# Sorting tokens by expert with one-hot products instead of a scattered copy, and writing finished rows straight to the output

## The chip, the core and the metric

The kernel runs on one core of a Trainium2 chip: TensorE (PE, with its weight loads PEld), VectorE (DVE), ScalarE (ACT), GpSimd (POOL) and SyncE (SP), whose queue issues most DMAs; 16 DMA engines move the data. The metric is the device time in microseconds of one execution, as the median of several runs. It is 482.02 us before the change (481.67 to 482.78 over three runs).

## The reference

Four batches of 1024 tokens with 256 features pass a gated cross-attention (16 heads of 16, 154 keys) and then a gated mixture of 8 experts, where each token goes to the one expert that its router prefers:

```
x = x + tanh(g_xattn[0]) * xattn(layernorm(x), ctx_1024, w_q, w_k, w_v, w_o)
x = x + tanh(g_ffn[0]) * ffn(layernorm(x), router_w, router_b, expert_w, expert_b)

def ffn(x, router_w, router_b, expert_w, expert_b):
    logits = einsum('bsd,ed->bse', x, router_w) + router_b
    probs = softmax(logits, axis=-1)
    weights, top1 = max(probs, axis=-1), argmax(probs, axis=-1)
    y_all = einsum('bsd,eod->bseo', x, expert_w) + expert_b
    return take_along_axis(y_all, top1) * weights      # one expert's row per token
```

All is float32.

## The kernel before

Each engine runs one list of steps. The tables PE_STEPS, ACT_STEPS, DVE_STEPS, POOL_STEPS and SP_STEPS say at which step of its engine each piece of work stands ("weigh" number 31 at step 517 of PE, say), BANKS gives each PE step its PSUM bank, and semaphores between the pieces do the waiting. An engine never passes a piece whose data is late.

**Attention.** The unit is half a batch (512 tokens). Rows are loaded (`x_load`), normalised (`stats1`, `apply1`), turned (`x_turn`) and multiplied (`query`). `rough` products with their `maxima` on DVE give the row maxima; exact scores (`score`, `exp`) are then weighed with the values (`weigh`, 8 per batch, 32 in all, numbers 0 to 31, each copied out by `pv_copy` on ACT). Denominators go through small DMAs (`den_load`, `merge`, `rec_store`, `rec_load`), `norm` divides, `project` and `residual` give the new rows in `x1`.

**Routing.** For each half `stats2`, `pow2` (POOL) and `apply2` normalise again into `xn2`, `x2_turn` and `logits` follow, and `route` makes `oh`, one row of 8 with a one at the chosen expert. For each group of tokens, `rank` on PE counts them per expert and `place` on DVE turns this into a destination row `idx` per token: the experts' tokens stand one after the other, each expert's share padded to whole tiles of 128 rows. A group of n tiles of tokens therefore has n + 7 sorted tiles. There are five groups: batches 0, 1 and 2 with 15 sorted tiles each, and the two halves of batch 3 with 11 each, 67 in all.

**Experts.** `scatter` (POOL, an indirect DMA per 128 tokens) writes the rows of `xn2` to a sorted DRAM area that zero_fill cleared at the start, `sorted_load` (SP) reads up to four sorted tiles, and for each pair of tiles `s_turn` (PE), `s_copy` (ACT), `expert` (PE, with the weights that register `tile_e` picks), `e_copy` (DVE) follow. `sorted_store` (SP) writes them to a second area, `gather` (POOL) brings each token's row back in token order when all of the group are stored, `combine` (DVE) multiplies by the router's weight and adds `x1`, and `out_store` (SP) writes 512 rows.

## Time and profile before

| | before |
|---|---|
| median of 3 runs | 482.02 us |
| the profiled execution's own time | 482.91 us |
| its span in the profile | 481.2 us |
| granted TensorE clock, mean | 0.903 |
| PE busy | 377.4 us (78%) |
| DVE busy | 286.6 us (60%) |
| ACT busy | 175.4 us (36%) |
| POOL busy | 124.9 us (26%) |
| DMA | 67.70 MB, mean 141 GB/s |

The 1.7 us between the span and the profiled execution's time lie outside the profile. Shares are averages over the whole span, over stages with different limits.

### The profile page before, as it was taken

How to read it: one execution, taken by the hardware profiler on the slowest of the kernel's cores; microseconds unless marked ns; L12 is line 12 of the kernel's file. 1: busy time of each engine (PE TensorE's matmuls, PEld its weight loads, DVE VectorE, ACT ScalarE, POOL GpSimd, SP SyncE). 2: the span in 40 equal slices, each digit the busy share in tenths (PEclk: the TensorE clock that was granted, in tenths of full speed). 3: DMA queues.
4: the chain of work that ended last, by engine and by line, in shares of the span. 5: the costliest groups of instructions: out<-in, count | busy, mean ns of one | idle time of the engine just before them, and what ended most of it. 6: DMA issues, size and time to landing. Idle time of an engine off the chain costs nothing.

```text
span 481.2 us, 6932 instructions
## 1 busy us (share of the span) xinstructions
PE 377.4 (78%) x1884; PEld 217.8 (45%) x1884; DVE 286.6 (60%) x771; ACT 175.4 (36%) x384; POOL 124.9 (26%) x167
## 2 busy tenths in 40 slices
PE   1697669786994896979799958995999899894760
PEld 1664333232542552456555335462444367673550
DVE  5989998473961374777255656374695445544221
ACT  2363026653664354432153413721545441210100
POOL 8721040201201201700002760010600700363203
PEclk9999789998998797988799997998897999989695
DMA  7399949694187184479402569939452355557542
GB/s 229 110 297 295 152 138 122 104 124 108 37 117 72 57 97 50 140 197 142 129 1 77 165 198 146 283 104 132 116 196 63 109 155 169 165 167 252 171 153 87
DMA packets 57007, 67.70 MB, mean 141 GB/s; under 512 B 9612, under 2 KB 49292, under 8 KB 56460
## 3 DMA queue, kind: packets, MB, share of 16 engines
q1 hardware_dynamic: 53900, 58.88, 55.9%
q0 software_dynamic: 3072, 8.39, 5.6%
q8 instruction: 18, 0.29, 0.3%
q14 instruction: 17, 0.14, 0.1%
HBM read 29.36 MB, written 20.84 MB: 104 GB/s over the span
## 4 chain that ended last, share of the span: by engine, by line
PE 36%; DMA 22%; DVE 13%; SPq 11%; issue 9%; POOL 6%; ACT 3%; POOLq 0%; ACTq 0%; DVEq 0%
PE bank L766 7%; PE bank L705 6%; DVE mx L978 5%; DMA den_pack<-pv 5%; PE bank L693 4%; SPq L467 4%; PE bank L691 4%; DMA rec_rows<-rec_pack 3%; DMA rec_row<-rec_rows 3%; PE bank L642 3%; DMA xn<-in_x 3%; SPq L459 3%; PE bank L675 3%; SPq L491 2%; DMA qstack<-nmT 2%
## 5 line engine op out<-in xcount | busy, mean ns | idle before, releaser
L978 DVE TENSOR_REDUCE mx<-bank 128x3 f32<-128x462 f32 (+1 forms) x192 | 98.9, 576 | 20.3 <-PE bank L652 20.1
L808 ACT ACTIVATE probs<-bank 128x512 f32<-128x512 f32 x160 | 85.1, 612 | 41.2 <-PE bank L675 40.6
L766 PE MATMUL bank<-ewT,xsT 128*128 x268 | 74.6, 411 | 9.0 <-ACT xsT L908 7.6
L652 PE MATMUL bank<-kblock,qp 128*128 128x462 bf16 (+1 forms) x192 | 51.1, 364 | 13.8 <-issue 5.4
L766 PEld LDWEIGHTS bank<-ewT,xsT 128*128 128x128 f32 x268 | 49.9, 205 | 24.9 <-issue 15.5
L1115 DVE COPY xs<-bank 128x512 f32<-128x512 f32 (+1 forms) x36 | 23.1, 651 | 52.1 <-PE bank L768 52.1
L908 ACT COPY xsT<-bank 128x512 f32<-128x512 f32 (+1 forms) x36 | 19.7, 561 | 85.4 <-PE bank L753 85.2
L675 PE MATMUL bank<-qstack,kstack 97*128 97x512 bf16 x128 | 42.1, 398 | 5.9 <-DMA qstack<-nmT 5.8
L1215 POOL DMA_INDIRECT sorted_rows<-xn,idx x28 | 27.7, 991 | 64.1 <-DVE tile_e L1108 33.8
L1196 POOL TENSOR_TENSOR qp<-rq,qp 128x512 bf16<-128x512 f32 x16 | 19.7, 1242 | 95.0 <-ACT qp L874 95.0
L705 PE MATMUL bank<-wT,attnT 128*128 128x256 f32 x128 | 34.0, 425 | 7.1 <-DVE attnT L1033 6.8
L691 PE MATMUL bank<-probs,vals 128*32 128x512 f32 x256 | 35.7, 632 | 3.1 <-ACT probs L808 2.1
L693 PE MATMUL bank<-probs,vrem 128*128 128x512 f32 x64 | 37.9, 675 | 0.0
L815 ACT COPY pv<-bank 128x512 f32<-128x512 f32 x32 | 18.7, 586 | 51.9 <-PE bank L693 51.9
L652 PEld LDWEIGHTS bank<-kblock,qp 128*128 128x128 bf16 x192 | 19.1, 103 | 37.0 <-issue 28.1
L1230 POOL DMA_INDIRECT xn<-expert_rows,idx x28 | 27.1, 970 | 29.4 <-DMA expert_rows<-xs 21.9
L753 PE MATMUL bank<-ident,xs 128*128 128x128 f32 x134 | 21.9, 295 | 15.9 <-DMA xs<-sorted_rows_half 7.9
L642 PE MATMUL bank<-xnT,wT 128*128 128x512 f32 x64 | 33.3, 651 | 0.0
L705 PEld LDWEIGHTS bank<-wT,attnT 128*128 128x128 f32 x128 | 26.9, 215 | 14.3 <-DVE attnT L1033 9.8
L1201 POOL TENSOR_TENSOR rs<-ve,neg_half 128x4 f32<-128x4 f32 x8 | 8.7, 1084 | 76.1 <-DVE ve L933 76.0
L1122 DVE SCALAR_TENSOR_TENSOR xn<-xn,wt,shared_b 128x256 f32<-128x256 f32 x32 | 16.6, 582 | 16.2 <-DMA xn<-expert_rows_half,idx 9.9
L753 PEld LDWEIGHTS bank<-ident,xs 128*128 128x128 f32 x134 | 16.2, 151 | 22.0 <-DMA xs<-sorted_rows_half 8.3
(132 smaller groups left out, 482.4 us busy)
## 6 DMA issues: line engine op xcount, KB each, us to landing
qstack<-qp SPq DMA_DIRECT2D x48, 256.0 KB, 9.6
xs<-sorted_rows SPq DMA_DIRECT2D x11, 512.0 KB, 5.0
expert_rows<-xs SPq DMA_DIRECT2D x11, 512.0 KB, 3.7
xn<-in_x SPq DMA_DIRECT2D x8, 512.0 KB, 5.7
shared_b<-in_x SPq DMA_DIRECT2D x4, 1024.0 KB, 11.3
rec_row<-rec_rows SPq DMA_DIRECT2D x16, 256.0 KB
out<-xn SPq DMA_DIRECT2D x8, 512.0 KB, 2.9
xs<-in_L_ffn_expert_w SPq DMA_DIRECT2D x2, 1024.0 KB, 9.9
```

What stands on the lines that cost most here:

```text
L642: mm = pe.matmul(F[:, :], wT[:, 2, kc, c * P:(c + 1) * P], xnT[:, kc, part(hf)], start=kc == 0, stop=kc == C - 1)
L652: pe.matmul(F[:, 0:(hi - lo) * KV], qp[0][:, c, t * P:(t + 1) * P], kblock[:, c, lo:hi, :], start=True, stop=True).then_inc(made["rough"], 1)
L675: mm = pe.matmul(F[:, :], kstack[:, b % 2, slot(h0 + k), 0:P], qstack[:, slot(h0 + k), part(hf)], start=True, stop=True)
L691: pe.matmul(F[32 * j:32 * j + 32, :], vals[:, b % 2, pr, par, j, :], probs[:, g % 2, j, :], start=True, stop=False, skip_group_check=True)
L693: pe.matmul(F[:, :], vrem[:, b % 2, pr, par, :, :], probs[:, g % 2, 4, :], start=False, stop=True, skip_group_check=True).then_inc(made["w ...
L705: mm = pe.matmul(F[:, i * D:(i + 1) * D], attnT[:, pr, t * P:(t + 1) * P], wT[:, 3, pr, :], start=pr == 0, stop=pr == 1)
L753: mm = pe.transpose(F[:, (q * C + c) * P:(q * C + c + 1) * P], xs[:, m % RING * SC + lo % SC + q, c * P:(c + 1) * P], ident[:, :])
L766: pe.matmul(F[:, q * D:(q + 1) * D], xsT[:, j % 2, q, kc * P:(kc + 1) * P], ewT[:, bass.ds(e, 1), kc, :], start=kc == 0, stop=False)
L808: act.activation(probs[:, g % 2, k, :], F[:, :], ACT.Exp, scale=SCALE).then_inc(probs_done, 1)
L978: dve.tensor_reduce(mx[:, t, :].rearrange("p (h c) -> p h c", c=C)[:, lo:hi, c], F[:, 0:(hi - lo) * KV].rearrange("p (h k) -> p h k", k=KV ...
L1215: pool.indirect_dma_start(out=sorted_room[room], out_offset=bass.IndirectOffsetOnAxis(ap=idx[:, b % 2, t:t + 1], axis=0), in_=xn2[:, t, :] ...
L1230: pool.indirect_dma_start(out=yg[:, t, :], out_offset=None, in_=expert_room[room], in_offset=bass.IndirectOffsetOnAxis(ap=idx[:, b % 2, t: ...
```

## The change

1. One array `xcat` holds, for each token, its normalised row, its residual row and its router weight, side by side (513 numbers). After routing, `row_store` (SP) writes it to DRAM in token order. Nothing is scattered, and there are no cleared rooms (zero_fill goes).
2. `place` still computes each token's sorted position. It is split into tile number and place within the tile; `inv_a` (DVE) makes one-hot matrices of both, `inv` (PE) multiplies them, so that for each sorted place the number of its token comes out, and `inv_b` (DVE) turns that into `ids`. Padding places get an index out of range, which the DMA skips.
3. Per sorted tile, one indirect DMA on POOL (`gather`) fetches its 128 rows of 513 numbers into one of 8 places of `xs` (RING = 8), waiting until that place's last output is written; `combine` (DVE) forms the finished row from PSUM in place; one indirect DMA on POOL (`out_scatter`) writes it to the output. `e_copy`, `sorted_load`, `sorted_store`, `out_store` and the old gather are gone.
4. The groups are batch 0, batches 1 and 2 together, and batch 3: 15 + 23 + 15 = 53 sorted tiles.
5. All five step tables and BANKS are new. x is loaded as (t p) instead of (p t): token t*128 + p lies in partition p.

```diff
-    GROUPS = [(b, 0, T, 0) for b in range(B - 1)] + [(B - 1, 0, TH, 0), (B - 1, TH, T, 1)]
-    TILES = [t1 - t0 + E - 1 for _, t0, t1, _ in GROUPS]
+GROUPS = [(0, 2), (2, 6), (6, 8)]
+    TILES = [TH * (h1 - h0) + E - 1 for h0, h1 in GROUPS]
+    RING = 8
...
+    "row_store": (64, 76, 96, 108, 112, 122, 135, 136),
...
+                n = sp_at.get(("row_store", step))
+                if n is not None:
+                    g = GROUP_OF[n]
+                    sp.wait_ge(xn2_done, TH * (n + 1))
+                    sp.wait_ge(wt_done, n + 1)
+                    sp.dma_start(row_tiles[g][n - GROUPS[g][0]], xcat[:, n % XR, :, 0:ROW]).then_inc(rows_stored[n % XR], 16)
...
+                    if n >= XR:
+                        sp.wait_ge(rows_stored[n % XR], 16 * (n // XR))
...
+                    sp.dma_start(xcat[:, n % XR, :, D:2 * D], x_tiles[n // NH][:, ts, :]).then_inc(residual_in[n % XR], 16)
...
+                c = pe_at.get(("inv", step))
+                    for t in range(hi - lo):
+                        mm = pe.matmul(F[:, 0:2 * TILES[g]], in_place[:, t, :], token_of[:, t, :, 0:TILES[g]],
+                                       start=lo + t == 0, stop=lo + t + 1 == CHUNKS[g][-1][1], skip_group_check=True)
...
-                    dve.tensor_copy(xs[:, r:r + hi - lo, :].rearrange("p q d -> p (q d)"), F[:, 0:(hi - lo) * D]
-                                    ).then_inc(ys_done, 1)
...
+                    for q in range(hi - lo):
+                        r = (TILE0[g] + lo + q) % RING
+                        dve.scalar_tensor_tensor(xs[:, r, D:2 * D], F[:, q * D:(q + 1) * D], xs[:, r, 2 * D:2 * D + 1],
+                                                 xs[:, r, D:2 * D], ALU.mult, ALU.add).then_inc(y_done, 1)
...
-                    for t in range(hf * TH, (hf + 1) * TH):
-                        pool.indirect_dma_start(out=sorted_room[room],
-                                                out_offset=bass.IndirectOffsetOnAxis(ap=idx[:, b % 2, t:t + 1], axis=0),
-                                                in_=xn2[:, t, :], in_offset=None).then_inc(scattered[hf], 16)
...
+                    if m == TILE0[g]:
+                        pool.wait_ge(ids_done, g + 1)
...
+                    if m >= RING:
+                        pool.wait_ge(written[r], 16 * (m // RING))
+                    pool.indirect_dma_start(out=xs[:, r, 0:ROW], out_offset=None, in_=rows[g],
+                                            in_offset=bass.IndirectOffsetOnAxis(ap=ids[:, g % 2, i:i + 1], axis=0),
+                                            bounds_check=P * TH * (GROUPS[g][1] - GROUPS[g][0]) - 1, oob_is_err=False
+                                            ).then_inc(gathered[r], 16)
...
+                    pool.wait_ge(y_done, m + 1)
+                    pool.indirect_dma_start(out=out_rows,
```

Two places of the new order matter most. First the end of POOL's list. Before, it holds batch 3's first scatters, batch 2's gathers, the last half's scatters and then eight gathers (`xn` is the token-ordered target, `rs<-ve,neg_half` is pow2):

```order
L1215 DMA sorted_rows<-xn,idx 1920x256 x4
L1201 TENSOR_TENSOR rs<-ve,neg_half 128x4
L1230 DMA xn<-expert_rows,idx 128x256 x8
L1215 DMA sorted_rows_half<-xn,idx 1408x256 x4
L1230 DMA xn<-expert_rows,idx 128x256 x4
L1230 DMA xn<-expert_rows_half,idx 128x256 x4
```

Of the change, the same end of POOL's list, from the second group's first gathers (token_rows1) to batch 3's (token_rows2). Each row is a run of gathers into `xs` or of writes to `out_0`:

```order
L1240 DMA xs<-token_rows1,ids 128x513 x5
L1226 TENSOR_TENSOR rs0<-ve,neg_half 128x4
L1249 DMA out_0<-xs,ids 4096x256 x3
L1240 DMA xs<-token_rows1,ids 128x513 x3
L1249 DMA out_0<-xs,ids 4096x256 x4
L1240 DMA xs<-token_rows1,ids 128x513 x4
L1226 TENSOR_TENSOR rs0<-ve,neg_half 128x4
...
L1249 DMA out_0<-xs,ids 4096x256 x7
L1240 DMA xs<-token_rows2,ids 128x513 x8
L1249 DMA out_0<-xs,ids 4096x256 x4
L1240 DMA xs<-token_rows2,ids 128x513 x3
```

From the first of these rows to the end of the list there are 38 gathers and 41 writes, 79 indirect DMAs, with two pow2 among them. The last half's pow2 stands behind 19 of them, and batch 3's gathers behind all writes of the second group.

Second, PE's list at the last `weigh` (the rows L678 and L680 of the change, L691 and L693 of before). Before, batch 2's first sorted tiles (`xs`) come directly behind it:

```order
L691 MATMUL bank<-probs,vals 32x512 x4
L693 MATMUL bank<-probs,vrem 128x512
L725 MATMUL bank<-rwT,x2T 128x8 x8
L748 TENSOR_LOAD tile_e x2
L753 MATMUL bank<-ident,xs 128x128 x4
```

Of the change, the second group's one-hot products (`token_of`, `in_place`) and a projection come there, and then the last three tiles of batch 0:

```order
L737 MATMUL bank<-token_of,in_place 128x46 x8
L678 MATMUL bank<-probs,vals 32x512 x4
L680 MATMUL bank<-probs,vrem 128x512
L692 MATMUL bank<-wT,attnT 128x256 x4
L737 MATMUL bank<-token_of,in_place 128x46 x8
L692 MATMUL bank<-wT,attnT 128x256 x4
L745 TENSOR_LOAD tile_e x2
L751 MATMUL bank<-ident,xs 128x128 x4
```

Counted from the tables, before has 16 pairs (30 sorted tiles) ahead of the last weigh and 37 tiles behind it; the change has 6 pairs (12 tiles) ahead and 41 tiles behind. What moved: all expert work of batches 1 and 2 now stands behind the attention of batch 3, and its pace is set by a single list of gathers and writes on POOL.

## Rows read from the trace of the kernel before

**Rows 1.** Stages of the span: us, busy us of each engine, clock, DMA share, GB/s.

```profile
0.00:80.00 80.00, 54.53 (x241) 32.72 (x242) 70.98 (x172) 27.95 (x78) 31.61 (x79) 0.91 0.82 196
80.00:140.00 60.00, 51.30 (x262) 22.76 (x264) 40.07 (x114) 33.34 (x65) 8.39 (x7) 0.97 0.64 98
...
338.00:390.00 52.00, 48.47 (x260) 22.43 (x259) 33.96 (x108) 27.33 (x55) 17.60 (x18) 0.91 0.40 124
390.00:440.00 50.00, 43.66 (x249) 34.75 (x247) 27.17 (x92) 9.18 (x19) 15.90 (x17) 0.97 0.56 183
440.00:481.00 41.00, 16.49 (x77) 12.62 (x77) 7.34 (x15) 3.11 (x6) 8.33 (x9) 0.74 0.45 149
```

**Rows 2.** ACT's pv_copy in time, weighs 0, 8, 15, 16 and 24.

```profile
80.54 0.59 ACT L815 COPY pv<-bank 128x512 f32<-128x512 f32 x1 [1.60 <-PE bank L693]
...
142.19 0.59 ACT L815 COPY pv<-bank 128x512 f32<-128x512 f32 x1 [0.77 <-PE bank L693]
...
205.49 0.59 ACT L815 COPY pv<-bank 128x512 f32<-128x512 f32 x1 [2.27 <-PE bank L693]
246.78 0.59 ACT L815 COPY pv<-bank 128x512 f32<-128x512 f32 x1 [1.47 <-PE bank L693]
...
345.14 0.59 ACT L815 COPY pv<-bank 128x512 f32<-128x512 f32 x1 [1.21 <-PE bank L693]
```

**Rows 3.** The chain that ended last, pieces: start, us, what.

```profile
275.63 6.95 DMA xn<-expert_rows,idx
282.78 3.55 issue
...
439.75 3.96 DMA sorted_rows_half<-xn,idx
443.72 3.99 DMA xs<-sorted_rows_half
...
466.54 2.52 DMA expert_rows_half<-xs
...
473.62 2.73 DMA xn<-expert_rows_half,idx
```

**Rows 4.** PE in time, tiles without a wait.

```profile
459.20 1.03 PE L766 MATMUL bank<-ewT,xsT 128*128 x4
...
460.17 1.03 PE L766 MATMUL bank<-ewT,xsT 128*128 x4
...
461.15 0.82 PE L753 MATMUL bank<-ident,xs 128*128 128x128 f32 x6
```

**Rows 5.** ACT and DVE in time, around the last weigh and its norm.

```profile
390.26 0.59 ACT L815 COPY pv<-bank 128x512 f32<-128x512 f32 x1 [1.30 <-PE bank L693]
401.41 0.69 DVE L1033 TENSOR_TENSOR attnT<-pv,rec_row 128x512 f32<-128x512 f32 x1
406.39 0.69 DVE L1033 TENSOR_TENSOR attnT<-pv,rec_row 128x512 f32<-128x512 f32 x1 [2.03 <-DMA rec_row<-rec_rows]
```

**Rows 6.** POOL in time: gathers, scatters, pow2.

```profile
423.11 0.97 POOL L1230 DMA_INDIRECT xn<-expert_rows,idx  x1 [0.30 <-issue]
424.38 0.95 POOL L1230 DMA_INDIRECT xn<-expert_rows,idx  x1 [0.30 <-issue]
...
413.80 1.04 POOL L1201 TENSOR_TENSOR rs<-ve,neg_half 128x4 f32<-128x4 f32 x1 [0.90 <-DVE ve L933]
```

**Rows 7.** Indirect DMAs of line 1215, scatters: from issue to landing.

```profile
DMA to landing us min/median/max: 2.4/2.5/4.8
```

**Rows 8.** POOL and DVE in time, where they lie beside each other.

```profile
195.09 1.32 POOL L1215 DMA_INDIRECT sorted_rows<-xn,idx  x1 [0.30 <-issue]
194.88 0.69 DVE L1033 TENSOR_TENSOR attnT<-pv,rec_row 128x512 f32<-128x512 f32 x1 [1.61 <-DMA rec_row<-rec_rows]
...
282.60 4.99 DVE L1122 SCALAR_TENSOR_TENSOR xn<-xn,wt,shared_b 128x256 f32<-128x256 f32 x4 [6.35 <-DMA xn<-expert_rows,idx]
430.34 1.66 DVE L1122 SCALAR_TENSOR_TENSOR xn<-xn,wt,shared_b 128x256 f32<-128x256 f32 x4
...
282.75 1.18 POOL L1196 TENSOR_TENSOR qp<-rq,qp 128x512 bf16<-128x512 f32 x1
```

More of the change, by code:

```diff
@@ L114 @@
+    "place": (214, 310, 342),
+    "inv_a": (215, 311, 316, 343),
+    "inv_b": (238, 319, 349),
+    "combine": (293, 295, 303, 308, 313, 315, 323, 324, 327, 328, 334, 336, 337, 340, 341, 344, 345, 346, 347, 348,
+        350, 351, 352, 353, 354, 355, 356, 357),
 }
@@ L214, in gated_block @@
             n = pe_at.get((name, step))
-            if n is not None:
+            if n is not None and BANKS[step] != ".":
                 bank_of[name, n] = int(BANKS[step])
@@ L543, in _ @@
[L543 to L550 removed]
+                    ts = slice(n % NH * TH, (n % NH + 1) * TH)
@@ L561, in begin @@
                         pe.wait_ge(ew_done[i % 2], i // 2 + 1)
+                    elif was == "expert":
+                        g, q = PAIR_OF[i]
+                        pe.wait_ge(y_done, TILE0[g] + PAIRS[g][q][1])
+                    elif was == "inv":
+                        pe.wait_ge(inv_read, CHUNK_OF[i][0] + 1)
                     else:
@@ L1110, in _ @@
+                j = dve_at.get(("combine", step))
                 if j is not None:
@@ L1218, in _ @@
[L1218 to L1232 removed]
+                m = pool_at.get(("gather", step))
```

511 lines of the change are left out of this document (245 added, 266 removed), and 58 rows, old and new, of tables (ACT_STEPS, DVE_STEPS, PE_STEPS).

## The prediction

> **What bounds the kernel now.** I read the stages first [rows 1]. In the first 80 us DVE is the limit (71.0 of 80 us busy), from 80 to 440 us it is PE, busy 75 to 93% of each stage, and from 440 us on nobody: PE is busy 16.5 of 41 us. Then the progress of the attention, as ACT's copies of the weighed values [rows 2]: weigh 0 at 80.5 us, weigh 8 at 142.2, weigh 15 at 205.5, then 41 us until weigh 16, weigh 24 at 345.1, and the last, weigh 31, at 390.3 [rows 5]. All 30 expert tiles ahead of weigh 31 lie between weigh 15 and 24. So the span has three parts: attention alone (to 205), attention mixed with experts (205 to 345), the rest of the attention (to 390), and 91 us behind it. Last the chain that ended last [rows 3]: in the mixed part it waits 7 us for a gather and 3.6 us more on DVE; at the end it goes through a scatter's landing (4.0 us), a sorted load (4.0), a sorted store (2.5) and a gather (2.7).
>
> **The head, up to the last weigh.** The change has 12 sorted tiles ahead of it where 30 were. One tile costs PE 0.97 us for its products (from 459.20 to 460.17) [rows 4] and 0.27 us for its two transposes (0.82 us for six), 1.24 us. So 18 tiles less are 22 us of PE. If every stall of before stays, weigh 31 comes at 390 - 22 = 368 us. I expect more, since the stalls of the mixed part belong to what goes: DVE no longer stands in its queue behind a gather, SP behind sorted stores. The pace without experts is known from the trace: weigh 0 to 15 took 125 us, 8.3 us each [rows 2]. From weigh 15 (205.5 us) 16 more at this pace are 133 us, plus 12 tiles at 1.24 us, 15 us: 353 us. A third bound is from below: the tables put 34 `rough` ahead of the first score where 53 were, and DVE, which limits there, needs about 0.5 us for each, so at best 9 us more: 344 us. The one-hot products are 32 short bf16 matmuls on PE and on DVE four times four instructions; the trace has nothing of their kind, so they cost between nothing and, taking every one of the 16 DVE instructions at the 0.69 us of a 512-wide one [rows 5], 11 us of DVE, which is busy 65% of the time there [rows 1]. I take nothing, as they are cover for no wait. I take 353 us, bounds 344 and 368.
>
> The cleared rooms and five DRAM passes over the rows also go (5 indirect or sorted copies become 3), which lightens the DMA engines, whose share was 0.82 in the first stage [rows 1]; the loads of x come in 1 KB pieces instead of 4 KB, which takes some of it back. Against it, SP gets a new way to stand still: each `residual_load` from the third on waits for a `row_store` two halves back to land, and the store waits for DVE's routing. Behind it in SP's queue stand the denominators' small DMAs. Six such waits at the 4.0 us of a 0.5 MB load [rows 3] would be 24 us of SP, which reach PE only where two units of slack are used up. I put none of it into the sum; it is a rival below.
>
> **From the last weigh to the second group's first gather.** These gathers need `ids`, for which DVE must pass `norm` 14 and a projection. In before `norm` 14 ended 11 us and `norm` 15 16 us after the last weigh [rows 5], as SP issued its record load behind a sorted store and others. In the new list that load stands right behind the denominators of weigh 30. I take 5 us, bounds 3 and 14.
>
> **The tail.** From there POOL's own list decides. It holds 79 indirect DMAs (38 gathers, 41 writes) and two pow2. Back to back they follow each other every 1.27 us (from 423.11 to 424.38) [rows 6], whatever waits have already been met, so 79 take 100 us; two pow2 at 1.04 us are 2 us [rows 6]. PE needs 41 x 1.24 = 51 us in that time and can't be the bound; its dips in clock fall into slack. The ring of 8 seldom adds: a place's next gather stands four or more DMAs (5 us) behind the write that frees it, against 2.5 us to land [rows 7]; at two places only two or three DMAs, perhaps 1 us. Between the second group and batch 3, POOL issues eight gathers (10 us) and then wants the first finished tile, whose way is a landing (2.5), transposes, copy and products of a pair at the lower clock (about 5) after the second gather: about 2 us of standing. The last write lands 2.5 us after its issue [rows 7]. Sum: 100 + 2 + 2 + 2.5, rounded 107 us. The last half's routing is hidden: its pow2 stands 19 DMAs (24 us) into the list, and before it was due 23 us after the last weigh [rows 5, 6].
>
> One price is unknown: a gather now fetches 2052 bytes a row with a bounds check, not 1024 without. The nearest row is 0.95 to 0.97 us for gather and scatter alike [rows 6], so POOL's time seems to go by the 128 rows. From below: rows that are out of range could be cheaper, down to the 7/15 of rows missing, 38 x 0.4 = 15 us less. From above: twice the bytes, twice the time, 38 x 0.96 = 36 us more. I take the same price.
>
> A shared port is weighed here. Where POOL and DVE work together, one scatter took 1.32 us instead of 0.96, beside DVE's `norm`, and four combines took 4.99 us instead of 1.66 beside POOL's tensor operation [rows 8]. The new combine reads one input from PSUM and only one from SBUF. By the rows, two or three `norm` and normalisations in the tail add 0.4 us each, 1 to 2 us. The Trainium skill (SBUF — State Buffer, "SBUF: two separate sides") says that GpSimd and a DVE instruction that takes the shared pair lock each other out for the whole instruction, so that a descriptor can't be written; by it each of about ten normalising instructions in the tail could hold POOL for its own time, an estimate of 4 to 7 us. That speaks against a kernel that hangs on POOL. I stay with the rows and leave the rest to the range.
>
> **Sum.** 353 + 5 + 107 = 465 us of span. Outside it lie 1.7 us, so 466.7 us for a profiled execution; before, that was 0.9 us above the median, so 466 us, 3% below 482.02. Of the two parts the head gives 37 us, and the tail takes 21 back (112 where 91 were).
>
> **Rivals.**
> 1. *The gather is dearer on POOL.* Everything is as above, but each of the tail's 38 gathers costs more. From 0.42 us each (16 us in all) there is no gain left; at the upper bound of 0.96 us the end is 466 + 36 = 502 us. For it: the rows are twice as long, an odd 2052 bytes, and carry a bounds check. Against: gather and scatter took the same, whatever side was indexed. 13%.
> 2. *The head keeps its stalls.* SP's six new waits or the denominators' DMAs hold PE as the sorted traffic did; weigh 31 at 368 to 375 us, `ids` late. The end is 368 + 8 + 107, 483 to 490 us, no change or slower. For it: DMA waits also cost the part without experts. Against: that part is what I took the pace from. 14%.
> 3. *Experts never were on PE's path and the tail isn't POOL's.* Skipped rows make gathers cheap, weigh 31 at 345 us: 345 + 5 + 95, about 447 us. 9%.
> 4. *The port rule* bites in full: 466 + 5 = 471 us. Within the forecast's range; 10%.
> 5. *The forecast*, 455 to 478 us: 54%.
>
> **Chances.** What lies within 0.2% (1 us) of 482 us can't be told from no change. Faster: forecast, port rule, the third, and a small share of the first two, 75%. Within 0.2%: 3%. Slower: 22%. Range for 8 in 10: from 450 us (head at its lower bound, somewhat cheaper gathers) to 492 us (head at 368, `ids` 14 us late, or half of the dearer gather).
>
> **What the profile would show.** Right: the last pv_copy near 353 us; from about 5 us later POOL issues an indirect DMA every 1.27 us with few gaps to the end; PE is half idle behind it and its waits end with gathers; the chain of waits there is mostly POOL. Span of a gather on POOL 0.96 us. DVE has no combine of several us. Wrong: gathers above 1.3 us; POOL waiting for finished tiles in many places (PE or DVE late); pv_copy beyond 370 us with SP's residual loads ahead of the waits. The step I trust least is the head's 353 us, where a pace of one order is carried to another.

## The result and the profile after

The change made the kernel slower: 491.8 us (487.3 to 494.2) against 481.9 us for the kernel before measured beside it, a ratio of 1.022 (95% interval 1.016 to 1.029). A second measurement of it gave 493.6 us and 1.029 (1.022 to 1.036). Runs more than 1.5% above the fastest of their kernel are called slow, and the ratios are formed from the others, the fast ones. I had forecast 466 us, faster; the time lies on the other side of 482, though just inside my range of 450 to 492. The profiled execution has a span of 492.4 us, so the trace shows what the time is made of. First the stages, to be held against [rows 1] (us, then busy us of PE, PE's weight loads, DVE, ACT and POOL, the granted clock, the DMA share, GB/s).

```profile
0.00:80.00 80.00, 56.90 (x234) 31.63 (x235) 58.12 (x136) 30.43 (x81) 30.93 (x59) 0.85 0.62 135
80.00:140.00 60.00, 47.62 (x225) 20.97 (x225) 42.66 (x111) 29.09 (x56) 8.53 (x8) 0.89 0.72 92
338.00:390.00 52.00, 44.10 (x262) 29.66 (x260) 29.76 (x94) 13.35 (x27) 27.45 (x27) 0.97 0.50 140
390.00:440.00 50.00, 29.52 (x143) 22.43 (x142) 17.01 (x61) 5.67 (x11) 32.40 (x33) 0.78 0.34 100
440.00:492.00 52.00, 26.98 (x105) 19.66 (x105) 6.62 (x15) 4.37 (x8) 29.05 (x30) 0.70 0.21 61
```

DVE has 12.9 us less in the first stage. From 390 us on PE is busy for only 56.5 of 102 us, and its granted clock is 0.78 and then 0.70: between full speed and the lower level of 1.2 GHz, behind short pieces of work with idle time between them. POOL, with 61.5 of 102 us, is no engine that looks full either. Its transfers show why it still matters. ACT and POOL in time, around the last weigh [rows 2, 5]:

```profile
356.98 0.58 ACT L813 COPY pv<-bank 128x512 f32<-128x512 f32 x1 [2.27 <-PE bank L680]
361.17 1.04 POOL L1240 DMA_INDIRECT xs<-token_rows,ids  x1 [3.34 <-DVE ids L1137]
362.52 1.01 POOL L1240 DMA_INDIRECT xs<-token_rows,ids  x1 [0.31 <-issue]
```

The last weigh comes at 357.0 us instead of 390.3, and the middle group's (batches 1 and 2) first gather 4.2 us later. The head has given back 33 us. A gather takes 1.0 us of POOL and starts 1.31 us after the one ahead of it, where [rows 6] had 1.27. Then come 131 us of tail. What POOL waited for from 361 us on (us in total, times, the longest; `out` is a write, `xs` a gather), and the landing times of the 41 writes in that stretch:

```profile
POOL out L1249 <- DVE xs L1146: 11.2, 8, 3.2
POOL xs L1240 <- DMA out<-xs,ids: 10.4, 6, 5.3
POOL xs L1240 <- issue: 7.9, 26, 0.3
POOL out L1249 <- issue: 7.7, 26, 0.3
...
POOL xs L1240 <- DVE ids L1137: 3.3, 1, 3.3
```

```profile
DMA to landing us min/median/max: 2.1/2.4/8.2
```

A wait "for issue" of 0.3 us is the usual step between two transfers. The rest is 8.8 us for combines (11.2 less eight steps of 0.3) and 8.6 us for writes that had not landed. The first kind is five places, the two longest at the boundary between the middle group and batch 3 and ahead of the last writes:

```profile
452.48 1.03 POOL L1249 DMA_INDIRECT out<-xs,ids  x1 [3.24 <-DVE xs L1146]
...
477.37 0.97 POOL L1249 DMA_INDIRECT out<-xs,ids  x1 [2.93 <-DVE xs L1146]
```

The second kind is two places. SP's row stores beside POOL, and the chain of waits there:

```profile
381.03 0.37 SPq L530 DMA_DIRECT2D token_rows<-shared_b  x1
```

```profile
379.24 0.97 POOL L1249 DMA_INDIRECT out<-xs,ids  x1 [0.30 <-issue]
380.52 0.97 POOL L1249 DMA_INDIRECT out<-xs,ids  x1 [0.30 <-DMA out<-xs,ids]
381.80 1.05 POOL L1240 DMA_INDIRECT xs<-token_rows,ids  x1 [0.30 <-issue]
...
384.47 1.00 POOL L1240 DMA_INDIRECT xs<-token_rows,ids  x1 [0.30 <-issue]
389.32 1.00 POOL L1240 DMA_INDIRECT xs<-token_rows,ids  x1 [3.85 <-DMA out<-xs,ids]
```

```profile
380.52 8.04 DMA out<-xs,ids
...
401.42 8.23 DMA out<-xs,ids
```

The write of 380.52 us takes 8 us to land. Half a microsecond behind it SP issues the store of a half batch, 1026 KB. The second such store is issued at 401.84 us, and the write of 401.42 us takes 8.2 us. Last the end of the program: line 226 is where each engine leaves the block.

```profile
L226 POOLq DRAIN  x1: 10735/10735/10735, 481.4 to 481.4; - x1
...
L226 SPq DRAIN  x1: 13/13/13, 485.0 to 485.0; - x1
```

```profile
482.48 0.97 POOL L1249 DMA_INDIRECT out<-xs,ids  x1 [0.30 <-issue]
```

SP has seen every write landed by 485.0 us. POOL's drain ends at 481.4 + 10.7 = 492.1 us, and the span with it: 8.7 us behind the end of POOL's last transfer (483.45). In the kernel before, the same line reads

```profile
L220 POOLq DRAIN  x1: 8848/8848/8848, 471.0 to 471.0; - x1
```

It ends at 479.9 us, 5.3 us behind the last gather, while the last combines and the store [rows 3] ran to 481 us. It was there and hidden.

Term by term, forecast and trace:

| term | forecast, us | after, us |
|---|---|---|
| last weigh | 353 | 357.0 |
| to the middle group's first gather | 5 | 4.2 |
| 79 transfers | 100 | 102.0 (78 steps of 1.31) |
| two pow2 | 2 | 1.9 |
| waits for a write to land | "perhaps 1", not in the sum | 8.6 |
| waits for a combine | 2 | 8.8 |
| from the last write's issue to the end | 2.5 | 9.9 |

Between the starts of 79 transfers lie 78 steps; the forecast had counted one more. The right column adds up to the span of 492.4 us.

### The profile page after: what moved, and what is told of

Its sections match the earlier page's. It is cut to its first block, busy times and chain, and to the rows that moved or that the text cites. A ratio compares the mean times of both kernels' runs of the same rounds, so it can differ in the third digit from the quotient of the medians.

```text
span 492.4 us, 6700 instructions
## 1 busy us (share of the span) xinstructions
PE 370.4 (75%) x1816; PEld 210.5 (43%) x1816; DVE 277.3 (56%) x768; ACT 173.3 (35%) x376; POOL 168.6 (34%) x191
## 4 chain that ended last, share of the span: by engine, by line
PE 40%; DMA 28%; issue 10%; DVE 10%; SPq 5%; POOL 3%; ACT 2%; POOLq 0%; ACTq 0%; DVEq 0%
PE bank L764 8%; DMA den_pack<-pv 7%; DMA qstack<-qp 5%; PE bank L692 5%; DMA rec_rows<-rec_pack 4%; DVE mx L978 4%; SPq L476 4%; PE bank L680 4%; PE bank L662 4%; PE bank L678 4%; DMA out<-xs,ids 4%; DMA xs<-token_rows,ids 4%; PE bank L629 3%; PE bank L639 3%; DMA rec_row<-rec_rows 2%
## 5 line engine op out<-in xcount | busy, mean ns | idle before, releaser
L764 PE MATMUL bank<-ewT,xsT 128*128 x212 | 66.2, 448 | 8.8 <-ACT xsT L906 8.6
L1240 POOL DMA_INDIRECT xs<-token_rows,ids x53 | 53.9, 1018 | 48.3 <-DMA out<-xs,ids 18.7
L1249 POOL DMA_INDIRECT out<-xs,ids x53 | 53.3, 1005 | 48.7 <-DVE xs L1146 37.0
L1146 DVE SCALAR_TENSOR_TENSOR xs<-bank,xs 128x256 f32<-128x256 f32 x53 | 23.3, 479 | 72.6 <-PE bank L766 72.2
L639 PE MATMUL bank<-kblock,qp 128*128 128x462 bf16 (+1 forms) x192 | 51.2, 354 | 12.9 <-DVE mx L978 7.7
L764 PEld LDWEIGHTS bank<-ewT,xsT 128*128 128x128 f32 x212 | 43.4, 226 | 22.7 <-issue 14.7
L906 ACT COPY xsT<-bank 128x512 f32<-128x512 f32 (+1 forms) x28 | 15.7, 575 | 95.6 <-PE bank L751 95.6
L629 PE MATMUL bank<-xnT,wT 128*128 128x512 f32 x64 | 41.1, 786 | 9.9 <-ACT xnT L857 5.2
L751 PE MATMUL bank<-ident,xs 128*128 128x128 f32 x106 | 18.5, 308 | 29.5 <-DMA xs<-token_rows,ids 21.3
L680 PE MATMUL bank<-probs,vrem 128*128 128x512 f32 x64 | 36.0, 645 | 0.0
L678 PE MATMUL bank<-probs,vals 128*32 128x512 f32 x256 | 34.3, 608 | 0.9 <-ACT probs L806 0.6
L1022 DVE RECIPROCAL rec_pack<-den_pack 128x32 f32<-128x32 f32 x16 | 5.6, 350 | 45.8 <-DMA den_pack<-pv 30.0
L629 PEld LDWEIGHTS bank<-xnT,wT 128*128 128x128 f32 x64 | 15.6, 259 | 27.9 <-issue 21.9
```

What stands on the lines that cost most here:

```text
L629: mm = pe.matmul(F[:, :], wT[:, 2, kc, c * P:(c + 1) * P], xnT[:, kc, part(hf)], start=kc == 0, stop=kc == C - 1)
L639: pe.matmul(F[:, 0:(hi - lo) * KV], qp[0][:, c, t * P:(t + 1) * P], kblock[:, c, lo:hi, :], start=True, stop=True).then_inc(made["rough"], 1)
L678: pe.matmul(F[32 * j:32 * j + 32, :], vals[:, b % 2, pr, par, j, :], probs[:, g % 2, j, :], start=True, stop=False, skip_group_check=True)
L680: pe.matmul(F[:, :], vrem[:, b % 2, pr, par, :, :], probs[:, g % 2, 4, :], start=False, stop=True, skip_group_check=True).then_inc(made["w ...
L751: mm = pe.transpose(F[:, (q * C + c) * P:(q * C + c + 1) * P], xs[:, (TILE0[g] + lo + q) % RING, c * P:(c + 1) * P], ident[:, :])
L764: pe.matmul(F[:, q * D:(q + 1) * D], xsT[:, j % 2, q, kc * P:(kc + 1) * P], ewT[:, bass.ds(e, 1), kc, :], start=kc == 0, stop=False)
```

## Experiments

All times are medians; ratios are to the kernel before, measured beside it, with their 95% interval. "The row" below is the time from the middle group's first gather to the last write's issue in the profiled execution: 121.3 us in the changed kernel. Without the waits it would be 104 us, 78 steps of 1.31 us and two powers; in the other traces with all 79 transfers the row less its waits is 103 to 106 us. Where nothing else is named, "less" and "more" are against the changed kernel's 491.8 us. It stood beside only three of the runs; taken from the ratios, the differences come out up to 4 us smaller where a run was faster (6 us for each of the first two below, where the times give 8) and up to 2 us larger where it was slower. In kernels that are alike up to there the last weigh came between 354.1 and 359.0 us, so up to 5 us between two profiled executions lie ahead of every edit. The row is free of this.

### Without the last batch's row stores

```
-sp.dma_start(row_tiles[g][n - GROUPS[g][0]], xcat[:, n % XR, :, 0:ROW])
+if g < 2:
+    sp.dma_start(row_tiles[g][n - GROUPS[g][0]], xcat[:, n % XR, :, 0:ROW])
+else:
+    sp.dma_start(row_tiles[g][...][0:1, 0:1], xcat[0:1, n % XR, 0:1, 0:ROW])
...
-in_=rows[g],
+in_=rows[min(g, 1)],
```

> This kernel leaves out most of the last batch's row stores: each of the two stores of a half batch (2052 bytes of 512 tokens, issued at 381.03 and 402.2 us in the trace of the changed kernel) moves one single row, and the last group gathers its rows from the middle group's instead. Everything else stands, so every gather and every write is still issued. Theory A (the stores hold up GpSimd's transfers): a write issued at 380.52 lands in 8.04 us and one at 401.42 in 8.23 us, where 2.4 is the median, and GpSimd then stands for 3.85 and 5.35 us at a gather that wants the slot; without the stores both waits go, every write from 361 us on lands in under 3 us, and the time falls by 8 to 9 us, to 483 (from 491.8). Rival B (the stalls are only passed on, since the pairs' results come late in any case): GpSimd waits for combines instead, and the time falls by 3 us at most, to 489 or more. Rival C (slow landings belong to those writes themselves, by the rows that they skip): they stay, and so does the time.

483.6 us, ratio 1.010 (1.005 to 1.014): 8 us less, with most of the last batch's rows never stored and the middle group's gathered in their place. The landing line of the same stretch:

```profile
DMA to landing us min/median/max: 2.1/2.4/3.8
```

The same writes with the same skipped rows land in 3.8 us at most, so it was the stores (theory A). The waits for landings are gone but for 0.6 us, and the row is 111.3 us, 10 us shorter.

### The stores in quarters

```
+for t in range(TH):
+    sp.wait_ge(y_done, (19, 25)[n % NH] + 2 * t)
+    sp.dma_start(row_tiles[g][...][:, t:t + 1], xcat[:, n % XR, t:t + 1, 0:ROW])
```

> The whole computation; the last batch's two half-stores go out as eight stores of one tile (128 tokens, 263 KB) each, the first four behind the 19th, 21st, 23rd and 25th finished tile of the experts and the others behind the 25th to 31st, about 5 us apart, instead of 1 MB at a time. Leaving these stores out took 8.2 us off (483.6 from 491.8). Theory A (a burst of 1 MB holds up the writes in flight for 8 us, a burst of a quarter for about 2, which the eight slots of the ring take up): writes land in at most 4 us, GpSimd's two waits of 3.85 and 5.35 us go, and the time falls by 6 to 8 us, to 484 to 486. Rival B (the bytes themselves cost the time, however spread): it falls by less than 2 us, since eight smaller delays replace two.

483.7 us, ratio 1.010 (1.006 to 1.015). The same 8 us, with nothing left out, so it isn't the bytes by themselves. The quarters are smaller and also stand some 5 us apart behind finished tiles; which of the two helps isn't told apart. The slowest landing and POOL's waits from 358 us on:

```profile
DMA to landing us min/median/max: 2.1/2.4/4.4
```

```profile
POOL out L1254 <- DVE xs L1151: 8.7, 10, 2.7
...
POOL xs L1245 <- DMA out<-xs,ids: 2.2, 3, 1.5
```

Quarters don't rule the slow landings out: in two of the later runs that have them, the slowest write landed in 5.9 and 6.0 us, and one gather waited 3 us for it.

### The last five writes by SP

```
 m = pool_at.get(("out_scatter", step))
-if m is not None:
+if m is not None and m < 48:
...
+for m in range(48, TILE0[NG]):      # SP
+    sp.wait_ge(y_done, m + 1)
+    sp.dma_start(rows[NG][(m - 48) * P:(m - 47) * P, :], xs[:, m % RING, D:2 * D])
```

> This kernel leaves out the last five indirect writes (those issued from 477.37 us on): SyncE stores these five tiles' results, 128 rows each, into rows of a side buffer when they are finished, so the output lacks them. Theory A (the program's end is GpSimd's own closing drain, 8.7 us from the last indirect transfer's end at 483.45 to 492.2): the last indirect transfer now ends at about 474.4, the drain at 483 and the last store lands at about 483.5, so the time falls by 8 us, to 484 (from 491.8). Rival B (the end is tied to the last work of any engine, so that 8 us lie behind it in any case): the last combine still ends at 480.9 and the end stays at 490 to 492.

481.8 us, ratio 1.006 (1.000 to 1.012): 10 us less, although the half-stores of 1 MB and most waits for combines stand. DVE's last combine, and SP and POOL at the end:

```profile
474.36 1.00 POOL L1254 DMA_INDIRECT out<-xs,ids  x1 [0.30 <-issue]
477.07 4.62 SPq L534 DMA_DIRECT2D side_rows<-xs  x5
...
480.86 0.48 DVE L1151 SCALAR_TENSOR_TENSOR xs<-bank,xs 128x256 f32<-128x256 f32 x1 [1.47 <-PE bank L771]
```

```profile
L226 POOLq DRAIN  x1: 12737/12737/12737, 470.9 to 470.9; - x1
```

The drain ends at 483.6 us, 8.3 behind POOL's last transfer, and the end is 483.9. The last combine ends at 481.3 us, so only 2.6 us lie behind it where rival B wanted 8: theory A. The last store has landed at nearly the same time (SP leaves at 483.3), so in this run little of the drain stands out behind the other work.

### The drain by itself

```
+for r in range(RING):
+    pool.wait_ge(written[r], 16 * len(range(r, TILE0[NG], RING)))
+pool.memset(neg_half[:, :], -0.5)
```

> The whole computation; GpSimd, behind its last write, waits until all its writes have landed and then sets one small tile (128x8), so that it comes to its closing drain about 1.2 us after the last landing (484.6), at 485.8 instead of 481.5 to 483.5. Theory A (the drain works off something that the indirect transfers leave behind, and runs beside the landing): it ends where it did or a little later, at 492 to 494, so 0 to 2 us more than the changed kernel. Rival B (the drain is 8.7 us from whenever GpSimd comes to it): it ends at 494.5, 2 to 4 us more. Rival C (the drain is nothing but the wait for the last transfers' landing as GpSimd books it): the wait ahead of it takes its place and the time is the same within 0.5 us.

491.7 us, ratio 1.025 (1.013 to 1.036): no change that can be measured. POOL's last transfer ended at 476.9 us, and it came to its drain idle, with all its transfers landed, at 478.3 us, and still:

```profile
L226 POOLq DRAIN  x1: 8847/8847/8847, 478.3 to 478.3; - x1
```

8.85 us, as in the kernel before within a nanosecond. So it isn't a wait for the transfers' landing (rival C). It ends 10.3 us behind the last transfer instead of 8.7, as it only starts when POOL comes to it; that is rival B's way rather than theory A's. But 1.6 us lie inside the interval of the times, so this rests on one trace. The second kernel took the waits between the last four writes away, to see the kernel before's 5.3 us again:

```
-pool.wait_ge(y_done, m + 1)
+if m < 49:
+    pool.wait_ge(y_done, m + 1)
+elif m == 49:
+    pool.wait_ge(y_done, 53)
```

> The changed kernel with its last four writes behind one wait for all results (they start at 481 instead of 477 to 481), so that nothing stands between them, as nothing stood between the last four gathers of the kernel before, whose drain ended 5.3 us behind the last of them where the changed kernel's ended 8.73 behind. The last write then ends at about 486.1 instead of 483.4. Theory A (the drain is 8.85 us from when GpSimd's sequencer reaches it, and it reaches it sooner where the last transfers carry no waits): it ends 5.3 us behind, at 491.4, so the time is that of the changed kernel within 1 us. Rival B (the drain's length belongs to writes, or to this program's count of 106 transfers): 8.7 us behind, 494.8, 2 to 3 us more.

496.1 us, ratio 1.032 (1.023 to 1.040), 4 us more, of which 3.3 are the one wait for all results, and the drain ended 8.7 us behind the last write. Theory A has fallen. Why it was 5.3 us behind the gathers of the kernel before stays open.

### Half of the experts' products

```
-for kc in range(C):
+for kc in range(C if j < 8 else 1):
```

> This kernel leaves out half of the experts' products from the ninth pair on (one of two contraction blocks; gathers, transposes, bias, combines and writes stand), so a pair's products take some 1.9 us less at the lower clock (1.71 us of 3.8) and 0.95 less at the higher. Theory A (GpSimd's row of 79 indirect transfers every 1.30 us is the tail's bound, and TensorE's time counts only where GpSimd waits for a combine: 1.21, 1.92, 3.24, 2.93 and 0.96 us): each of these five waits shrinks by at most one pair's saving, so the time falls by 3 to 7 us, to 485 to 489. Rival B (TensorE, at the lower of its clock's two levels for much of the last 100 us, is the bound): 20 pairs save up to 1.9 us each and the time falls by 15 us or more, to 476 or less. Rival C: no change, if the waits are all set by the gathers' landings.

488.6 us, ratio 1.020 (1.014 to 1.026): 3 us less by the times, 1 by the ratios, whose intervals overlap. Rival B's 15 us are excluded. In the trace POOL's waits for combines went from 11.2 to 6.5 us, those for landings stayed at 10.1, and the row is 117.5 us, 4 less. PE, which had a granted clock of 0.78 and 0.70 in the changed kernel's last 102 us, is not the bound of the tail; it counts at the few places where POOL waits for a result (theory A).

### The last group's writes by SP

```
-if m is not None:
+if m is not None and m < 38:
...
-pool.wait_ge(written[r], 16 * (m // RING))
+if m - RING < 38:
+    pool.wait_ge(written[r], 16 * (m // RING))
+else:
+    pool.wait_ge(side_stored[r], 16)
```

> The changed kernel without its last group's 15 indirect writes: SyncE stores these tiles' results, 128 rows each, into a side buffer when they are finished (the output lacks them); gathers, products and half-stores of 1 MB stand. Theory A (the tail is GpSimd's row of indirect transfers, 1.30 us each, and behind it the closing drain): 15 transfers fewer are 19.5 us, the drain of 8.7 us then begins behind the last gather and is passed by the last pairs' work; from these 25 us come off and the time is 464 to 470, with the wait for half-stores kept. Rival B (TensorE at the lower clock and the way from gather to result are the bound, GpSimd's waits show that it has room): the last result still ends at 475 or later, and the time is 477 or more.

The four runs lie at 469.2, 474.1, 480.1 and 480.5 us. The ratio, 0.983 (0.973 to 0.994), is that of the two lower ones, 471.6 us on average and 22 us less than the changed kernel beside it; the median of all four is 477.1 us. Theory A's range ended at 470 us and rival B's began at 477, so the times decide for neither. The profiled execution is the one of 480.5 us. In it the row is 105.4 us with its 64 transfers, 16 less. Without its waits it would be 85.4 us, so POOL's own work fell by 18.5 us as theory A has it, but the waits rose from 17.4 to 20.0 us, as POOL now stood longer for the pairs that free its slots. Of its gathers in the last group:

```profile
456.80 1.00 POOL L1248 DMA_INDIRECT xs<-token_rows,ids  x1 [5.02 <-DMA side_rows<-xs]
...
464.68 1.00 POOL L1248 DMA_INDIRECT xs<-token_rows,ids  x1 [2.96 <-DMA side_rows<-xs]
```

In this execution POOL's drain ends at 475.8 us, and the last combine ends at 476.1 and its store after it, with the end at 478.8. So here the way from a gather to its result is about as long as POOL's own work: take one away, and the other ends last. That rests on one execution, one of the two longer ones. The orders that follow are about both.

### Other orders for POOL, one pair at a time on PE

The order of POOL's last 75 entries (G gather, W write, P power) as the changed kernel has it, and in the orders tried. All but the alternating one are tried with the stores in quarters:

```
changed      WWWGGGWWWWGGGGPWWWWGGGWWGGGWWWWGGGWWGGWWWWWWWGGGGGGGGWWWWGGGWWWWGGGGWWWWWWW
alternating  WWGGWWGGWWGGWPGWWGGWWGGWWGGWWGGWWGGWWGWWWGGGGWWGGWWGGWWGGWWGGWWGGWWGWWWWWWW
even         WWWGGWGWGWGWGPWWGWGGWWGWGGWWGGWGWGWWGWGWWGGGWWGWGWGWGGWGWGWWGGWGGWWWGWWWWWW
even, second WWWGGGWWWWGGWWGPGGGWWWWGGWWGGWGWGWGGWWWGWGGGGWWWGGGWWWGGWGWGWGWGWGWGWWWWWWW
refined      WWWGGGWWWWGGPGWWGGGWWWWGGWWGGWGWGWGGWWWGGWGGGWWWGGGWWWGGWGWGWGWGWGWGWWWWWWW
```

> The whole computation, with GpSimd's last 75 entries put in another order: two writes and two gathers in turn, where the changed kernel has runs of up to seven writes and then eight gathers, and with the last group's indices (inv_b) computed by VectorE two pairs earlier, so that its first gathers stand among the middle group's last writes. Theory A (17 us of waits between transfers, 8 of them because a whole run of gathers stands behind a run of writes and its first pair's result is then waited for): from a count with 1.30 us a transfer, 3.45 and 2.5 us to land and 5 us for a pair, the waits for combines (10.3 us in all) nearly vanish, while the two waits behind the row stores (9.2 us) and the 8.7 us of closing drain stay; the time falls by 6 to 10 us, to 482 to 486. Rival B (pairs' results are late because TensorE is slow, whatever the order): GpSimd waits as long in other places and the time moves by less than 3 us. Rival C (more transfers in flight at once land later): gathers above 3.5 us, no gain.

497.3 us, ratio 1.037 (1.031 to 1.044): 5 us more than the changed kernel, and no theory had that sign. POOL's waits from 359 us on:

```profile
POOL xs L1245 <- DMA out<-xs,ids: 26.5, 17, 6.1
...
POOL out L1254 <- DVE xs L1151: 0.3, 1, 0.3
```

The waits for combines are gone, as meant, and 17 waits for landings have come instead. A gather that stands two transfers behind the write that frees its slot would be issued 2.6 us after it; the write lands in 2.4, but a POOL that has stopped starts its next transfer only 0.8 us after what it waited for (here a landing at 412.43 us), and so later than if it had never stopped:

```profile
413.23 1.04 POOL L1245 DMA_INDIRECT xs<-token_rows,ids  x1 [1.09 <-DMA out<-xs,ids]
```

> The whole computation, with the spread stores of the run beside it, the last group's indices computed two pairs earlier, and GpSimd's last 75 entries in an order in which a gather stands at least three transfers behind the write whose slot it takes (in the strictly alternating order each of some 14 gathers stood two behind, and waited 0.6 to 1.1 us for it, restart included: that order took 497.3 instead of 491.8). Theory A (a static order without such waits lets GpSimd go on at 1.31 us a transfer): a count gives the last write at 469 us, plus 9.7 to the end: 477 to 481, so 11 to 15 us less than the changed kernel. Rival B (results come too late for this row of writes, as TensorE works at the lower clock): waits for combines of 1 us and more, and 483 to 487. Rival C (the order is worth nothing): as with the spread stores alone, 484 to 486.

The even order, and `"inv_b": (238, 319, 346)` for `(238, 319, 349)`, which every order but the changed kernel's has. 485.5 us, ratio 1.010 (1.000 to 1.020). Theory A has failed. The time and the row of 111.9 us are those of the spread stores alone (rival C), and rival B's waits of over 1 us for combines are there as well, three of them. At its two longest waits (2.60 and 2.31 us, for combines) PE's own list is the cause. It turns the rows of two pairs and then does the products of both, so a pair's product waits for the next pair's gathers. I changed seven pairs of steps over:

```
+for at in (503, 512, 521, 533, 537, 541, 547):
+    swap = {at: at + 1, at + 1: at}
+    for name in ("s_turn", "expert"):
+        PE_STEPS[name] = tuple(swap.get(n, n) for n in PE_STEPS[name])
+    BANKS = BANKS[:at] + BANKS[at + 1] + BANKS[at] + BANKS[at + 2:]
```

> The whole computation with the spread stores (483.7 us), and with seven pairs of TensorE's steps changed over: the changed kernel turns the rows of two pairs of tiles (s_turn, s_turn) and then does both products (expert, expert), so the first pair's product stands behind the gathers of the second; here each pair's product stands right behind its own turn. Theory A (the waits of 2.69 us at 440.9, 2.28 at 465.1 and 1.5 at 402.6 in the spread run come from results that wait for gathers that they don't need): the first result of the last group comes 2 to 3 us earlier, those waits shrink to under 1 us each, and the time falls by 3 to 5 us, to 479 to 481. Rival B (TensorE now stands about 0.6 us for ScalarE's copy in each pair, at the lower clock 5.3 us for a pair beside the 5.2 of its four transfers): no change within 1.5 us, or up to 3 us more.

490.5 us, ratio 1.022 (1.014 to 1.030): 7 us more than the spread stores alone, 5 by the ratios, so theory A has failed. The row is 116.3 us, 4.4 more; the rest is the head, whose last weigh came at 358.6 us here and at 354.1 there, ahead of every edit. In POOL's old order seven writes stand in a row at the end; three pairs' results are wanted one behind the other, and PE now stands for ACT's copy between them (11 times, 11.9 us from 420 us on, against 4 times, 3.4 us). That is rival B's mechanism, at more than its price.

> The whole computation with the spread stores, the pairs one by one, the last group's indices two pairs earlier, and GpSimd's last 75 entries in an order without short steps between a write and the gather that takes its slot. Theory A (GpSimd's row of 79 transfers at 1.31 us, with no wait in it, is the floor of this tail: 105 us with two powers): waits in all under 3 us instead of 7, the last write 108 us behind the first gather, and 477 to 480 us. Rival B (pairs one by one are too slow at the lower clock): 483 or more. Rival C (the order is worth nothing beside the single pairs): as those, 479 to 481.

The second even order. 483.8 us, ratio 1.010 (1.006 to 1.013): with it the single pairs do no harm, and the row is 109.8 us, 2 less than with the spread stores alone and 2 more than theory A's 108. The time is that of the spread stores alone and outside theory A's 477 to 480; but the last weigh came at 358.0 us, 3.9 us later than there, with no edit ahead of it.

### The middle group's indices earlier

PE's two one-hot products and the vector steps around them stand 2 to 5 steps earlier:

```
+PE_STEPS = reordered(PE_STEPS, 491, (493, 491, 492, 496, 494, 495))
+DVE_STEPS = reordered(DVE_STEPS, 315, (316, 315, 319, 317, 318))
```

> The whole computation with the spread stores (483.7 us) and the middle group's indices sooner: its two one-hot products stand 2.5 and 4 us earlier in TensorE's steps (behind a score and ahead of the last weigh instead of around the projections), and the vector steps that prepare and read them stand ahead of a combine and of the last normalization. Theory A (from 361 us on GpSimd's row of 79 transfers sets the end, so what counts is when it starts): the first gather of the middle group comes 3 to 4 us earlier beside the last weigh (1 us behind it or less, instead of 4.2), and the time falls by 2 to 4 us, to 480 to 482. Rival B (the results or the last batch's preparation set the pace): GpSimd waits for a combine or a power instead, and the time stays at 483 to 485.

483.9 us, ratio 1.006 (1.003 to 1.010). The first gather comes 0.65 us behind the last weigh instead of 4.2, and no gain is clear of the noise: in the old order the row is 116.3 us, 4.4 more than with the spread stores alone, with 10.9 us of waits for combines. Rival B.

> The same earlier indices, on the run with single pairs and the even order (483.8 us, whose row of transfers was the shortest, 109.8 us from its first gather to its last write). Theory A: 2 to 4 us less than that run, 480 to 482, which is the kernel before within what can be measured. Rival B: no change from 483 to 485.

478.5 us, ratio 0.997 (0.994 to 1.000): 5 us less than without the earlier indices. The row is the same, 110.0 us, so the 3.5 us by which the first gather comes earlier are kept, where the old order turned them into waits. The rest is the head, which was 3.5 us shorter in this profiled execution than in the other.

> The whole computation: spread stores, single pairs, earlier indices, and the even order with three entries changed over where the run before it (478.5 us) still waited: the eighth power and a gather stand ahead of write 19, which waited 1.76 us longer than a transfer's usual 0.30 for its result, and gather 38 ahead of write 33, which waited 1.27. Theory A (the row of transfers has no other reserve, and filling its waits shortens it one for one): 107 us from the first gather of the middle group to the last write instead of 110, and a time of 475 to 477, under the kernel before (481) by 1%. Rival B (the pairs' results come later as their gathers do, so the waits turn up elsewhere): 478 to 479.

475.3 us, ratio 0.995 (0.992 to 0.999). This version is faster than the kernel before, by 0.5%, which the interval only just sets apart from nothing, and 16 us faster than the changed kernel (13 by the ratios). ACT and POOL at both ends of its row, its waits, and the drain:

```profile
354.23 0.59 ACT L839 COPY pv<-bank 128x512 f32<-128x512 f32 x1 [2.27 <-PE bank L706]
354.88 1.10 POOL L1266 DMA_INDIRECT xs<-token_rows,ids  x1 [0.30 <-DMA out<-xs,ids]
```

```profile
460.40 0.98 POOL L1275 DMA_INDIRECT out<-xs,ids  x1 [0.30 <-issue]
```

```profile
POOL out L1275 <- DVE xs L1172: 2.0, 6, 0.5
...
POOL xs L1266 <- DMA out<-xs,ids: 1.2, 4, 0.3
```

```profile
L247 POOLq DRAIN  x1: 11150/11150/11150, 459.0 to 459.0; - x1
```

The row is 105.5 us, and only 0.4 us of it are waits beyond the usual step. Only in this form is the tail what I had forecast for the change: POOL's row of 79 transfers. The drain ends 8.7 us behind it, unhidden. (The profiled execution, with a span of 470.3 us, is the shortest of the twelve.)

> The same kernel with TensorE's pairs two and two again, as the changed kernel has them. Theory A (in this order of GpSimd a result that waits for the next pair's gathers comes too late): waits of 1 to 3 us for combines come back in two or three places of the last 60 us, and the time is 3 to 6 us more than beside it, 479 to 482. Rival B (single pairs are worth nothing, since with the stores spread alone they made the time no shorter but 7 us longer): the same time within 1 us, or less.

478.5 us, ratio 1.003 (0.999 to 1.006): 3 us more than beside it, with 6.8 us of waits for combines, the longest 2.2, and a row of 110.3 us: theory A. So single pairs, beside a row that was 4.4 us longer in the old order, shorten it by 4.8 in this one.

The changed kernel itself stood beside three of these runs: the last group's writes by SP, and the single pairs in the old and in the second even order.

> The changed kernel itself, as the measure for the three runs beside it: 491.8 us, 1.02 times the kernel before, with its two waits behind the half-stores, its drain of 8.7 us and about 131 us from the first gather of the middle group to the end.

493.6 us. Its row is 121.2 us, with 7.7 us of waits for landings and 8.4 for combines, as in the first measurement. In these four kernels the last weigh came between 357.0 and 358.6 us, in the others that are alike up to there between 354.1 and 359.0. I don't know where the head's scatter comes from.

## Why the prediction was wrong

**The head's number was right, its way there in part luck.** 353 us forecast, 357.0 measured, inside its bounds of 344 and 368. But the sum went from weigh 15 at 205.5 us [rows 2] with 148 us behind it. The first and the sixteenth copy of the changed kernel:

```profile
71.11 0.58 ACT L813 COPY pv<-bank 128x512 f32<-128x512 f32 x1 [2.18 <-PE bank L680]
...
218.08 0.58 ACT L813 COPY pv<-bank 128x512 f32<-128x512 f32 x1
```

Weigh 0 came 9.4 us earlier, as the third bound had it, weigh 15 12.6 us later, and the 16 weighs and 12 tiles behind it took 139 us. The pace of weigh 0 to 15 was 9.8 us each and not 8.3. The tables have 144 `rough` ahead of weigh 15 where 109 were, so work of the second half had moved into the first, which I had not counted; that this is the whole reason isn't shown. Two misses of 9 and 13 us took each other back. The one-hot products, taken as nothing, cost DVE 4 x 1.2 us for the widest instruction. SP's `residual_load` waited for row stores four times, 11.5 us in all, and never 4 us; rival 2 was not it. **To the first gather**: 5 us forecast, 4.2 measured. **The price of a gather** was right: 1.00 us of POOL at 2052 bytes a row. (The lower bound took 7/15 of the rows as missing; in the middle group it is 7 of 23 tiles.) Rivals 1 and 3 are out. The step between two transfers was 1.31 us and not 1.27, so that 78 steps took 102 us where I had 100 for 79.

**The tail was the step that failed**: "107 us" was 131.2. Three of its terms were wrong.

- *"The last write lands 2.5 us after its issue."* It landed in 2.1 us, and the program ended 9.9 us after it. The drain on POOL was in the trace of the kernel before, hidden behind the last combines and a store. I had looked for what hides an added cost, and not for what the removed work at the end had been hiding. 7.4 us.
- *"The ring of 8 seldom adds."* I took the landing of a write from stretches where no large transfer was under way [rows 7]. The change itself puts two transfers of 1026 KB there, and I had listed SP's stores only as something that waits. My sum had nothing for it, not even the "perhaps 1 us" that I had named. It was 8.6 us, and leaving the stores out or cutting them in four took about as much back (8 us by the times, 6 by the ratios).
- PE *"can't be the bound; its dips in clock fall into slack"*, and *"about 2 us of standing"*. As a bound it wasn't: half of the products took 4 us off the row. But a list in a fixed order has no slack that can be moved. POOL waited 8.8 us for combines in five places, the longest at the boundary and ahead of the last writes, where I had 2. 6.8 us.

The rest is 1.9 us for the steps and powers. 7.4 + 8.6 + 6.8 + 1.9 is 24.7 us, which is what lies between the terms as I added them, 106.5 us, and 131.2. With 4.0 us of the head, and 0.8 less to the first gather, it leads from 464.5 us, which I had rounded to 465, to 492.4. None of my rivals named the mechanism: the slower cases were a dearer gather and a stalled head, and neither happened. That the range reached to 492 us, and so just over the measured time, is luck, as its upper end was made of them. Of what I said would show the forecast wrong, POOL waiting for finished tiles did show.

**The shared port.** From 361 us on no transfer took POOL more than 1.06 us; the one of 1.57 us stands at 354.99 us, beside DVE's 1.22 us of one-hot comparison. By the Trainium skill (SBUF — State Buffer, "SBUF: two separate sides") I had estimated 4 to 7 us for the tail; the trace of the changed kernel shows at most 1. In seven of the other runs batch 3's comparison met a transfer in the tail, which then took 1.92 to 2.08 us, in four more one of 1.42 to 1.53 us. With the spread stores:

```profile
408.35 2.08 POOL L1245 DMA_INDIRECT xs<-token_rows,ids  x1 [0.30 <-issue]
```

```profile
408.30 1.22 DVE L1118 TENSOR_TENSOR in_place<-place_p,split_f 128x1024 bf16<-128x1024 f32 x1
```

So DVE can hold up a transfer of POOL, as the page has it, but the price was about 1 us, and it came from an instruction that the change brings with it. Of the normalising instructions only one `norm` held a transfer, in one run, to 1.45 us.

**The slow landings.** A write issued at 380.52 us landed at 388.56, with a store of 1 MB issued at 381.03 whose kind lands in 7.7 us: about when the store did. The Trainium skill (DMA: Bandwidth & Descriptors, "Queues, rings and completion order") says that a transfer's semaphore write on a DMA engine comes only after all earlier writes of that engine, whatever queue they are from, and that an engine takes its queues in turn. The first agrees with a small write that is told landed with the large one. No run here tells it from plain sharing of the engines.

## What to carry to other kernels

When a change takes work off the end, look in the old trace for what ended just ahead of it, drains included: it is the next bound. When a tail hangs on one queue in a fixed order, add to its issue every place where a slot's transfer must land or a result must come, with a large transfer under way beside it, and 0.8 us for each restart. Improvements to such an order can bring nothing one by one, or lengthen the row by 4 us as here, and together save 8 us on top of the spread stores (7 by the ratios).

## What the hardware showed that I hadn't expected

- POOL's drain at the end of the block: 8.7 us from the end of the last indirect transfer in the thirteen runs in which POOL writes to the end, and also where its last four writes carried no waits, 8.3 and 7.5 us where SP stores the last tiles, 5.3 us in the kernel before, and 8.85 us by itself behind an idle POOL.
- An indirect write of 128 rows of 1 KB lands in 2.4 or 2.5 us (the medians of the runs), but in 8.0 and 8.2 us beside a store of 1026 KB. The slowest of a run's tail took 7.2 to 8.9 us in the eight runs with such stores, 3.6 to 6.0 in the eight with quarters, and 3.8 without.
- POOL starts a transfer 0.30 us behind the end of the one ahead, but about 0.8 us after the landing when it has had to wait for one (388.56 to 389.32 us in the changed kernel, 412.43 to 413.23 in the alternating order).
- A transfer that POOL starts beside DVE's 1.22 us one-hot comparison took it up to 2.08 us instead of 1.0.
- A gather of 2052 bytes a row and a write of 1 KB a row cost POOL the same 1.0 us.
